# Causal attention with TensorE's steps taken in couples, and extra matmuls in rows of four

**Trace summary.** The page is one execution under the profiler, slowest core; times in us unless marked ns, Lnnn a source line. Parts: engine busy times, 40 slices in busy tenths (PEclk is TensorE's granted clock), DMA queues, the critical chain, the costliest instruction groups (busy, mean ns, idle before and its releaser), DMA issues.

```text
span 2207.1 us, 31732 instructions; the slowest of 8 cores (2197.7 to 2207.1 us)
## 1 busy us (share of the span) xinstructions
PE 2007.6 (91%) x10896; PEld 816.0 (37%) x10896; DVE 934.1 (42%) x1320; ACT 927.8 (42%) x1333; POOL 644.3 (29%) x938
## 2 busy tenths in 40 slices
PE   6988889998898888899999999987888999999995
PEld 2432222232343333344444444433333444444442
DVE  1013343413587678322432221785674223434326
ACT  1345567877676556411121120775564111222200
POOL 1021110100264446422131100554464421324203
PEclk9998999999999999999999999999999999999997
DMA  9420010100620200266214420203001993059302
GB/s 208 67 39 1 1 39 1 39 1 1 134 77 15 44 1 1 48 115 107 39 27 77 76 46 1 59 19 58 1 1 21 147 158 59 1 86 153 77 6 77
DMA packets 64873, 117.49 MB, mean 53 GB/s; under 512 B 7356, under 2 KB 9532, under 8 KB 64720
## 3 DMA queue, kind: packets, MB, share of 16 engines
q0 software_dynamic: 46000, 81.80, 23.5%
q1 hardware_dynamic: 18720, 33.65, 4.8%
HBM read 171.70 MB, written 16.78 MB: 85 GB/s over the span
## 4 chain that ended last, share of the span: by engine, by line
PE 76%; ACT 7%; DVE 6%; issue 6%; DMA 2%; POOL 2%; DVEq 0%; SPq 0%; ACTq 0%; POOLq 0%
PE PS L1438 14%; PE PS L1366 13%; PE PS L1368 12%; PE PS L392 5%; PE PS L700 4%; PE PS L372 3%; PE PS L297 3%; PE PS L305 3%; PE PS L924 3%; PE PS L250 3%; PE PS L733 2%; PE PS L244 2%; ACT AR L1268 2%; ACT AR L562 2%; PE PS L1164 2%
## 5 line engine op out<-in xcount | busy, mean ns | idle before, releaser
L1366 PE MATMUL PS<-AR 128*128 128x512 bf16 x1344 | 513.0, 382 | 5.7 <-DVE AR L1493 5.3
L1368 PE MATMUL PS<-AR 128*128 128x512 bf16 x1344 | 512.9, 382 | 0.0
L1493 DVE SCALAR_TENSOR_TENSOR AR<-PS,FBIA,AR 128x512 bf16<-128x512 f32 (+1 forms) x176 | 131.9, 750 | 466.1 <-ACT AR L1464 466.1
L1438 PE MATMUL PS<-AR 128*128 128x512 bf16 (+1 forms) x1408 | 318.8, 380 | 7.5 <-DVE AR L1493 7.5
L562 ACT ACTIVATE AR<-PS 128x1024 bf16<-128x1024 f32 (+1 forms) x320 | 270.1, 904 | 125.9 <-PE PS L372 124.4
L1464 ACT ACTIVATE AR<-PS,FBIA 128x512 bf16<-128x512 f32 (+1 forms) x176 | 120.7, 687 | 472.6 <-PE PS L1368 463.3
L1631 POOL DMA_DIRECT2D AR<-fw1p x172 | 92.6, 545 | 434.2 <-PE PS L1368 389.7
L1268 ACT ACTIVATE AR<-PS 128x1024 bf16<-128x1024 f32 x144 | 143.9, 1000 | 147.1 <-PE PS L1172 146.3
L1438 PEld LDWEIGHTS PS<-AR 128*128 128x128 bf16 (+1 forms) x1408 | 133.9, 97 | 193.8 <-issue 44.7
L1366 PEld LDWEIGHTS PS<-AR 128*128 128x128 bf16 x1344 | 131.8, 98 | 169.1 <-issue 12.3
L1368 PEld LDWEIGHTS PS<-AR 128*128 128x128 bf16 x1344 | 132.1, 98 | 159.6 <-issue 3.2
(11 more groups left out here) (146 smaller groups left out, 2631.8 us busy)
## 6 DMA issues: line engine op xcount, KB each, us to landing
AR<-fw1p POOLq DMA_DIRECT2D x172, 256.0 KB, 4.6
AR<-fw POOLq DMA_DIRECT2D x42, 256.0 KB, 6.0
XT<-xt SPq DMA_DIRECT2D x32, 256.0 KB, 7.6
xin_spill<-XT SPq DMA_DIRECT2D x32, 256.0 KB, 3.8
AR<-rot SPq DMA_DIRECT2D x32, 256.0 KB, 4.3
XT<-xin_spill POOLq DMA_DIRECT2D x32, 256.0 KB, 8.7
out_xt<-XT SPq DMA_DIRECT2D x32, 256.0 KB, 2.8
AR<-wkvT POOLq DMA_DIRECT2D x16, 256.0 KB, 13.7
```

The costliest lines, as they stand in the source:

```text
L1366: pe.matmul(out=bank(e, ch, 0, 512, 0, hcs), lhsT=e.w1(c, 0)[:, dc * 128:dc * 128 + hcs], rhs=e.h2n(ch, dc), start=(dc == 0), stop=(dc == ...
L1368: i = pe.matmul(out=bank(e, 2 + ch, 0, 512, 0, hcs), lhsT=e.w1(c, 1)[:, dc * 128:dc * 128 + hcs], rhs=e.h2n(ch, dc), start=(dc == 0), stop ...
L1438: i = pe.matmul(out=bank(e, 4 + j % 2), lhsT=e.w2(c)[0:HCS[c], j % 8 * 128:j % 8 * 128 + 128], rhs=e.u(c)[0:HCS[c], j // 8 * 512:j // 8 * ...
L1493: dve.scalar_tensor_tensor(out=e.u(c)[0:hcs, ch * 512:(ch + 1) * 512], in0=bank(e, ch, 0, 512, 0, hcs), scalar=e.B1A(l, c)[0:hcs, 0:1], in ...
```

**Starting point.**

| | before |
|---|---|
| median of three runs | 2212.63 us (2209.47 to 2309.64) |
| profiled execution: its time, its span | 2208.65 us, 2207.1 us |
| TensorE busy, share of the span | 2007.6 us, 91% |
| VectorE, ScalarE, GpSimd busy | 934.1, 927.8, 644.3 us |
| causal attention, 141.3 to 571.3 us: TensorE, ScalarE, VectorE busy | 383.9, 301.0, 145.2 us |
| spans of the eight cores | 2197.7 to 2207.1 us |
| mean granted clock of TensorE, by core | 0.971 to 0.977 |

**Task.**

```python
q = x @ Wq.T ; k, v = split(x @ Wkv.T)             # 16 heads of 64
sim = (q * dh**-0.5) @ k.T                          # causal: -max above the diagonal
e = exp(sim - max)
out = (e @ v) / (sum(e) + 1e-8)
x = layernorm(x + out @ Wo.T)
for l in range(2):
    x = local_attention_and_mlp(x, l)
return layernorm(x)
```

**Patch.** TensorE's loop takes two steps in a turn: four score matmuls of steps s and s+1, then the eight matmuls of steps s-2 and s-1, then extras. The extras go in rows of four, spread evenly over the couples of a pair of heads, from the first couple on (in pair 5 from the middle). Since four steps' exponentials are alive at once, they get a fourth buffer. VectorE casts the next chunk's x in pair 6, behind the copy of q, and no longer in pair 7 ahead of it; the first half of the layer norm's application goes behind it too.

```diff
-    e.ptA = lambda s: ar[:, o_p + s % 3 * 1024: o_p + s % 3 * 1024 + 1024]
+    pt_at = (o_p, o_p + 1024, o_p + 2048, 6144)
+    e.ptA = lambda s: ar[:, pt_at[s % 4]: pt_at[s % 4] + 1024]
...
 def extras_at(tc, hp, k):
-    n, m = extra_count(tc, hp), 4 * tc + 4
-    k0 = m // 2 if hp in (5, 7) else 1
-    cuts = list(range(0, n + 1, 8)) if hp != 4 else list(range(0, 8, 8)) + list(range(8, n + 1, 4))
-    rows = [range(a, b) for a, b in zip(cuts, cuts[1:])]
-    return [i for j, row in enumerate(rows) if k == k0 + j * (m - k0) // len(rows) for i in row]
+    n, m = extra_count(tc, hp) // 4, 2 * tc + 2
+    c0 = m // 2 if hp == 5 else 0
+    return [4 * j + i for j in range(n) if k // 2 == c0 + j * (m - c0) // n for i in range(4)]
...
-    for s, (tc, hp, tj) in enumerate(STEPS):
+    for s in range(0, len(STEPS), 2):
+        tc, hp, tj = STEPS[s]
         pe_scores(pe, e, s)
+        pe_scores(pe, e, s + 1)
         if s > 1:
             pe_pv(pe, e, s - 2)
+            pe_pv(pe, e, s - 1)
         for i in extras_at(tc, hp, tj):
             pe_extra(pe, e, tc, hp, i)
...
             dve_o_num(dve, e, *AP[n - 1])
-        if hp == 7 and tc < 3:
-            dve.wait_ge(*g.on("q_mm", tc, 7))
-            for dc in range(DC):
-                dve.tensor_copy(out=e.xb(dc), in_=xs(e, dc, tc * 512 + 512)).then_inc(*g.done("xq_cast", tc + 1, dc))
         if n > 0:
...
             dve_la_rows(dve, e, tc - 1, 7, 6)
-        elif hp == 6 and tc > 0:
-            dve_la_apply(dve, e, tc - 1, 0, 4)
         if n + 1 < len(AP):
             dve_q_out(dve, e, *AP[n + 1])
+        if hp == 6 and tc < 3:
+            for dc in range(DC):
+                dve.tensor_copy(out=e.xb(dc), in_=xs(e, dc, tc * 512 + 512)).then_inc(*g.done("xq_cast", tc + 1, dc))
...
+        elif hp == 6 and tc > 0:
+            dve_la_apply(dve, e, tc - 1, 0, 4)
         elif hp == 7 and tc > 0:
```

**Predicted.** TensorE and ScalarE were taken to bound attention in turn; 27 us if TensorE bounded everything, but about 1 us for fifteen pairs and 0.3 for nine gave 17 to 18 us saved: 2195 us, range 2177 to 2211.

**Effect.** New time over old: 0.9983, so close to no change.

The changed kernel takes 2207.43 us (median), the kernel before 2210.68 us beside it: ratio 0.9983, interval 0.9977 to 0.999, or 3.7 us less. The medians hold a few executions in which half of the chip ran slower at a lower clock; ratio and difference are of the others alone. The forecast was 2195 (2177 to 2211).

A forecast was written before the change was run, and what follows sets the result against it.

The forecast's parts named there:

- the cast's earlier place: VectorE's cast of the next chunk's x, done earlier: claimed only to move a wait of VectorE; no size given.
- 0.3 us saved in each of pairs 6 and 7: Chunks 1 to 3: about 0.3 us saved in each of the nine pairs of heads not carrying 24 extras.
- 1 us a pair in chunks 1 to 3: Attention: about 1 us saved in each of the fifteen pairs of heads that carry 24 extras.
- ScalarE's part: Couples without extras: 1.88 us of ScalarE, as before, against 1.5 of TensorE, so gain falls only in couples with a row.
- The couple with a row: Chunks with many key tiles: a couple with a row takes 2.45 us against 1.74 + 0.92 in the old order.
- Chunk 0: No gain: last row of q ends at the pair's end, next scores wait about 1 us for its copy, as already before.

**Why the forecast gain was too large.**

The forecast was 17 to 18 us, summed from pairs of heads; in the traces attention's pairs became 6.7 us shorter, and the time fell by 3.7 (ratio 0.9983). The direction was right, the size wrong by a factor of four to five. By parts, with the lengths of pairs taken from the copies of numerators:

- **The layer norm of pair 6, behind a late q and the casts: the main cause.** The forecast said that the cast's earlier place only moves a wait of VectorE, said nothing of the layer norm's new place, and counted 0.3 us saved in each of pairs 6 and 7. They became 7.8 us longer in chunks 1 to 3, 9.6 us off. In its new program order VectorE does 3.6 us of casts and 5.0 us of layer norm between the copy of q and the copy of the numerators, and TensorE's next accumulation waits for the second: 4.0 us in pair 6 of chunk 1, 3.47 us in that of chunk 2, and then about 5 us at a granted clock of 0.50 (1.00 there before; core 1). With the layer norm of pair 6 cut to 8 columns and all else as changed, casts included, these waits of pair 6 are gone, pairs 6 and 7 went from 7.8 us longer than before to 1.2 us shorter, attention from 6.7 to 16.8 us shorter, and the time to 0.9927 of before. That comes near the size forecast for the whole, but in part by luck: 6.2 us of it lie in chunk 0, where nothing was forecast. VectorE's new order alone, on the kernel before, cost 7 us (1.0032).
- **The old order does not give it back whole.** With couples and VectorE's old order the time was 0.9968 of before, about half of what was wanted: there the second half of the layer norm, in pair 7, came behind a late q and in front of the numerators. And with q ready early (one row, at the pair's start) the layer norm met GpSimd's masks instead: 0.9957.
- **Couples (two steps in a turn) in pairs 0 to 3: half the size.** The forecast took 1 us a pair in chunks 1 to 3; twelve pairs gave 6.6 us, 0.55 each, 5.4 off. Couples alone don't give it: with the old order and rows of eight these pairs became 0.5 us longer, with the old order and rows of four 5.7 us shorter. Rows of four without couples were not run. What the forecast had too small is ScalarE's part: it charged ScalarE's time only to couples without a row and took it to be the same before. With the exponential on 384 of 512 columns the twelve pairs became 13.7 us shorter than before instead of 6.6. The kernel before was not run with that cut, but there TensorE waited only 1.6 us for exponentials in these pairs. The couple with a row takes the 2.49 us that was reckoned (2.45), but 3.20 where it follows one without a row, since it then waits for an exponential.
- **Pairs 4 and 5** gave 1.9 us and not 3.9. In chunk 2 pair 4 is 3.8 us shorter and pair 5 as much longer: there TensorE waits 2.73 us for an exponential that stands behind two ScalarE instructions of the layer norm, and then has a granted clock of 0.66 and 0.81 where it had 1.00 (core 1). That this chain is the cause was read from the trace only, not tested.
- **Chunk 0**, where no gain was forecast since the scores would wait for q's copy as before, became 5.9 us shorter over seven pairs. The wait is there, but 0.95 us where it was 1.60, and the granted clock was 0.93 to 1.00 where it had been 0.81 to 0.91. VectorE's new order alone gave 1.5 us of this kind; the rest was not taken apart.

The sum: -17.7 + 9.6 + 5.4 + 2.0 - 5.9 = -6.6, against 6.7 measured. That the time itself fell by 3.7 only goes with a first pair 1.5 us longer and a start of attention 1.2 us later in the profiled execution; the second lies ahead of the change's code.

**What to carry to other kernels.**

When work is moved in the program order of an engine that is mostly idle (VectorE, 42% busy), look at what stands behind it in its queue: here 8.6 us moved in front of one short copy that TensorE needs. Such a move is cheap only where the wait that it fills is longer than the work; here VectorE had waited 2.58 us ahead of that copy. And when the bounding engine is relieved in a stage that a second engine nearly fills (0.87 against 0.94 us a step), count only what the second one lets through.

**What the runs showed of the hardware that was not expected.**

**VectorE's arithmetic on SBUF can hold up GpSimd's masks.** With VectorE's new order on the old TensorE loop one mask took 3.54 us instead of 0.41, while eight fp32 products and sums from SBUF to SBUF (0.62 us each, 2.49 for four) ran back to back; the mask ended 0.3 us behind the last of them, and TensorE waited 3.38 us for it. The Trainium skill's page "SBUF — State Buffer", section "Who interferes with whom", says that a VectorE instruction with two SBUF inputs contends with a GpSimd instruction that reads SBUF, and that the later one blocks until the first is through. The trace agrees that it blocks; here one mask was held over several VectorE instructions in a row and not over one. It isn't always so: one pair later in the same run four masks under the same kind of VectorE work took 3.40 us, 0.85 each.

**In chunk 0 waits were shorter and the clock higher.** From 150 to 188 us, core 1, the kernel before (length; busy us and count of TensorE, its loads, VectorE, ScalarE, GpSimd; granted clock, DMA share, GB/s):

```profile
150.00:188.00 38.00, 27.16 (x165) 9.35 (x164) 13.71 (x24) 19.27 (x33) 10.21 (x22) 0.86 0.00 1
```

and after:

```profile
150.00:188.00 38.00, 27.16 (x194) 11.71 (x196) 15.24 (x26) 21.32 (x38) 11.74 (x25) 0.96 0.18 30
```

In the same busy time the records count 194 matmuls where they counted 165. Over the eight cores the clock of this stretch was 0.81 to 0.91 before and 0.93 to 1.00 after. That the shorter waits (0.95 us for q's copy instead of 1.60) kept the clock up is argued, not tested.
